# Edge coefficients made during the first attention pass and loaded by eight chunks in the message pass

## The edit

The preparation no longer gathers attributes or makes coefficients. In the first attention pass ScalarE loads the attributes of 24 edge columns at a time and makes the eleven simple coefficients, VectorE the two sums; the result, ordered by chunk and not by step, is stored, for 66 of the 78 groups. In the message pass SyncE loads the coefficients of eight chunks at a time into a ring beside the rows' ring, and looks ten chunks ahead instead of three. ScalarE copies 39 coefficients per step to PSUM, before the squares of that step, after the landing of the chunk; its wait for the sums of two steps earlier now stands behind the squares. The records of the steps are packed in fewer words.

```diff
             for k in range(NBLK):
-                for buf, tab in ((rows_d, "dst_t"), (rows_w, "ew_t"), (rows_a, "attr_t")):
+                for buf, tab in ((rows_d, "dst_t"), (rows_w, "ew_t")):
                     pool.indirect_dma_start(...)
...
-            for k in range(NBLK):
-                sp.wait_ge(coz, NCOEF * (k + 1))
-                sp.dma_start(env["coef_d"][:, cols, :], o_co[:, q, :, :]).then_inc(st[q], 16)
+            sp.wait_ge(rp, 1)
+            sp.dma_start(env["mrec_d"], mrec[:, :]).then_inc(mst, 16)
...
-                    for col, a, w in single:
-                        act.activation(o_co[:, k % 2, :, col], at(a), ACT.Copy, scale=w).then_inc(coz, 1)
...
 # first attention pass, ScalarE, at the end of each step of a group
+            def attributes(g):
+                if g < GC:
+                    act.dma_start(attr[:, g % 2, :, :], env["attr_p"][:, g, :, :]).then_inc(S["attr"][g % 2], 16)
+            def coefficients(g, ch):
+                if ch == 0:
+                    act.wait_ge(S["attr"][g % 2], 16 * (g // 2 + 1))
+                    if g >= 2:
+                        act.wait_ge(S["cst"][g % 2], 16 * (g // 2))
+                    for d, (_, _, (a, w)) in enumerate(double):
+                        act.activation(second[:, d, :], attr[:, g % 2, a, :], ACT.Copy, scale=w).then_inc(S["c2"], 1)
+                for col, a, w in single[2 * ch:2 * ch + 2]:
+                    act.activation(coef[:, g % 2, :, col], attr[:, g % 2, a, :], ACT.Copy, scale=w).then_inc(S["c1"], 1)
+                if ch == NCH - 1:
+                    ...
+                    act.dma_start(env["coef_d"][:, g * T:(g + 1) * T, :], coef[:, g % 2, :, :]).then_inc(S["cst"][g % 2], 16)
+                    attributes(g + 2)
 # first attention pass, VectorE, at the sixth step of a group
+            def two_terms(g):
+                dve.wait_ge(S["c2"], len(double) * (g + 1))
+                for d, (col, (a, w), _) in enumerate(double):
+                    dve.scalar_tensor_tensor(out=coef[:, g % 2, :, col], in0=attr[:, g % 2, a, :], scalar=w, in1=second[:, d, :],
+                                             op0=ALU.mult, op1=ALU.add).then_inc(S["cd"], 1)
...
 # message pass, SyncE
+            def fetch(sp, half):
+                q, n = half % 2, min(HALF, NT - half * HALF) * C
+                sp.dma_start(co[:, q * HALF * C:q * HALF * C + n, :],
+                             env["coef_d"][:, half * HALF * C:half * HALF * C + n, :]).then_inc(cl[q], 16)
-            relay(nc, sp, S, L, NT, idx, env["src_p"], lastr, freed)
+            relay(nc, sp, S, L, NT, idx, env["src_p"], lastr, freed, HALF + 2, fetch, cl)
...
 # message pass, ScalarE
-                act.activation(co_ps[:, q, 0:T * NCOEF], co[:, q, :, :].rearrange("p t k -> p (t k)"),
-                               ACT.Copy).then_inc(cs, 1)
                 for ch in range(chunks):
                     _, chunk, first = record(act, mybir.EngineType.Activation, m, q, ch)
+                    landed(act, chunk)
                     if n or ch >= 2:
-                        act.wait_ge(ag, done(*back(m, q, ch)[:2], NCH, back(m, q, ch)[2]))
+                        bm, bq, bc = back(m, q, ch)
+                        act.wait_ge(rd, done(bm, bq, NCH, bc))
+                    act.activation(co_ps[:, ch % 2, 0:C * NCOEF],
+                                   co[:, bass.ds(first, C), :].rearrange("p r k -> p (r k)"), ACT.Copy).then_inc(cs, 1)
+                    if n or ch >= 2:
+                        act.wait_ge(a0, done(bm, bq, NCH, bc))
                     for r in range(C):
                         ... Square ...
-                    landed(act, chunk)
+                    if n or ch >= 2:
+                        act.wait_ge(ag, done(bm, bq, NCH, bc))
                     for r in range(C):
-                        act.activation(vals[:, ch % 2, r, 0:D], hv[...], ACT.Copy, scale=co[:, q, s, 12:13])
+                        act.activation(vals[:, ch % 2, r, 0:D], hv[...], ACT.Copy, scale=co[:, bass.ds(first + r, 1), 12])
...
 # message pass, VectorE
-                dve.wait_ge(cs, done(m, q, 1, 1))
                 for ch in range(chunks):
                     landed(dve, chunk)
+                    dve.wait_ge(cs, done(m, q, NCH, ch + 1))
```

More of the change, by code:

```diff
@@ L42 @@
 AHEAD = 3
+HALF = RING // 2
 REC = 3
@@ L76, in ring_groups, with coef_groups @@
     return ceil_div(nt, RING)
+def coef_groups(nt):
+    return ceil_div(nt * C, T)
 def coef_column(k, i):
@@ L134, in wigner_112, with build @@
     return r / np.linalg.norm(r)
-def build(nc, x_p, src_p, dst_t, dlast, ew_t, attr_t, weights, out):
+def build(nc, x_p, src_p, dst_t, dlast, ew_t, attr_p, weights, out):
     n_rows = x_p.shape[0]
@@ L142, in build @@
     SP = NBLK * P * C
-    assert NT + NBE <= MASK and n_rows == NBE * P and dst_t.shape[0] == NT + 1 and G >= 6 and NBE >= 4 and NT >= 6 * RING
+    assert NT + NBE <= MASK and n_rows == NBE * P and dst_t.shape[0] == NT + 1 and G >= max(6, coef_groups(NT) + 2) and NBE >= 4 and NT >= 6 * RING
     def scratch(name, shape, dt):
         return nc.dram_tensor(name, shape, dt, kind="Internal").ap()
-    coef_d = scratch("slot_coef", (P, SP, NCOEF), F32)
+    coef_d = scratch("chunk_coef", (P, coef_groups(NT) * T, NCOEF), F32)
     rec_d = scratch("step_records", (REC, NBLK, P), F32)
+    mrec_d = scratch("message_records", (1, NBLK * P), I32)
     kv_d = [scratch(f"kv{l}", (NBE * P, 2 * D), F32) for l in range(2)]
@@ L193, in step_tables @@
     dlr, wr, rec, lastr = env["dlr"], env["wr"], env["rec"], env["lastr"]
[L194 to L197, removed]
     R = C * P
@@ L226, in step_tables @@
         rows_w = sb("rows_w", [P, 2, R])
-        rows_a = sb("rows_a", [P, 2, 9 * R])
         rows_df = sb("rows_df", [P, R])
         rows_dl = sb("rows_dl", [P, R])
-        o_at = sb("o_at", [P, 9, P, C])
-        second = sb("second", [P, N_TWO, R])
-        o_co = sb("o_co", [P, 2, P * C, NCOEF])
+        mrec = sb("mrec", [1, NBLK * P], I32)
         ps = [c.enter_context(nc.psum_tensor(f"pt{i}", [P, 4, P], F32)) for i in range(3)]
-        pa = [c.enter_context(nc.psum_tensor(f"pa{i}", [P, 4, P], F32)) for i in range(4)]
+        pw = [c.enter_context(nc.psum_tensor(f"pw{i}", [P, 4, P], F32)) for i in range(3)]
         consts = sem("pre_consts"); consts0 = sem("pre_consts0"); dl_in = sem("pre_last"); cd = sem("pre_calc")
@@ L239, in step_tables @@
         rf = sem("pre_rowsf"); tr = sem("pre_tr"); ev = sem("pre_ev")
-        atc = sem("pre_attr"); coz = sem("pre_coef"); tw = sem("pre_two")
-        st = [sem(f"pre_store{q}") for q in range(2)]
+        mst = sem("pre_store"); ew = sem("pre_w")
         block = c.enter_context(nc.Block())
@@ L244, in step_tables @@
         B_READY = 18 + NBLK
[L247 to L251, removed]
         @block.gpsimd
@@ L281, in _ @@
                     .then_inc(bin_, 16)
-            for k in range(NBLK):
-                q = k % 2
-                cols = slice(k * R, (k + 1) * R)
-                sp.wait_ge(coz, NCOEF * (k + 1))
-                sp.dma_start(env["coef_d"][:, cols, :], o_co[:, q, :, :]).then_inc(st[q], 16)
-            for q in range(2):
-                sp.wait_ge(st[q], 16 * ((NBLK + 1 - q) // 2))
+            sp.wait_ge(rp, 1)
+            sp.dma_start(env["mrec_d"], mrec[:, :]).then_inc(mst, 16)
+            sp.wait_ge(mst, 16)
         @block.tensor
@@ L302, in _ @@
                     if n >= C:
-                        pe.wait_ge(ev, 2 * (n - C + 1))
-                    if n >= 2:
-                        pe.wait_ge(atc, 3 * (n - 1))
+                        pe.wait_ge(ev, n - C + 1)
+                        pe.wait_ge(ew, n - C + 1)
                     e = slice(r * P, (r + 1) * P)
                     pe.transpose(ps[r][:, 1, :], rows_dl[:, e], ident[:, :])
[L308 to L312, removed]
+                    pe.transpose(pw[r][:, 0, :], rows_w[:, q, e], ident[:, :]).then_inc(tr, 1)
         @block.scalar
@@ L317, in _ @@
                 k, r = n // C, n % C
+                here = slice(k * R, (k + 1) * R)
                 act.wait_ge(tr, n + 1)
[L319 to L328, removed]
-                    for col, a, w in single:
-                        act.activation(o_co[:, k % 2, :, col], at(a), ACT.Copy, scale=w).then_inc(coz, 1)
+                act.activation(wr[:, here].rearrange("p (n r) -> p n r", r=C)[:, :, r], pw[r][:, 0, :], ACT.Copy).then_inc(ew, 1)
         @block.vector
@@ L373, in _ @@
                 dve.tensor_copy(b_rows[:, w, :], ps[0][0:NBLK, w, :]).then_inc(br, 1)
-            two = 0
             for k in range(NBLK):
                 q = k % 2
-                dve.wait_ge(gat[q], 48 * (k // 2 + 1))
+                dve.wait_ge(gat[q], 32 * (k // 2 + 1))
                 if k:
@@ L388, in _ @@
                     dve.tensor_copy(dlr[:, here].rearrange("p (n r) -> p n r", r=C)[:, :, r], ps[r][:, 1, :]).then_inc(ev, 1)
[L389 to L402, removed]
```

(96 more changed lines are left out.)

20 lines of the change are left out of this document (10 added, 10 removed).

## The computation

```python
h = relu(layernorm(x))
x = x + attention(attention(h))     # two transformer convolutions, 4 heads of 32, softmax over the edges of a target
h = relu(layernorm(x))
# tensor product of h[src] (32 scalars, 32 vectors) with the edge's 9 attributes (1 + 3 + 5), summed by target
for k, (i1, i2, io) in enumerate(instructions):         # five of them, 3j symbols W3J[k], weights w0..w4
    seg = einsum('uvw,ijk,eui,evj->ewk', w[k], W3J[k], h[src], edge_attr, ...) * norm[k]
out = x + segment_sum(seg, dst) / sqrt(10)
```

## Baseline

| what | value |
| --- | --- |
| median of three runs | 6757.03 us (6754.56 to 6761.21) |
| profiled execution | 6753.87 us, span 6752.2 us |
| busy, VectorE / GpSimd / TensorE / ScalarE | 5912.7 / 4565.0 / 4447.8 / 3504.4 us |
| gathers of the attention passes, first start to last start | 252.1 to 4397.7 us |
| gathers of the message pass, first start to last start | 4624.7 to 6574.7 us |
| landing of a store of coefficients in the preparation | 7.7 us (median of five) |

### Profiler output for the unedited kernel

One profiled execution on the slowest core, in us unless ns is written; L12 is line 12 of the kernel. 1 busy time (PEld: TensorE's weight loads), 2 busy tenths in 40 slices (PEclk: granted clock), 3 DMA queues, 4 the chain that ended last, 5 costly groups with the idle time before them and its releaser, 6 DMA issues. The chain is left out here.

```text
span 6752.2 us, 132880 instructions
## 1 busy us (share of the span) xinstructions
PE 4447.8 (66%) x26486; PEld 3313.5 (49%) x26486; DVE 5912.7 (88%) x16168; ACT 3504.4 (52%) x11229; POOL 4565.0 (68%) x4814
## 2 busy tenths in 40 slices
PE   4666666777777666666677777733556666666668
PEld 3455555655666545555566666621233333333336
DVE  4678888999999867888889999978889999999996
ACT  5333344444444223334444444446677777777775
POOL 2477777777777157777777777715777777777770
PEclk7799999999999978899999999967999999999999
DMA  5433333333333343333333333333222222222222
GB/s 204 146 107 106 107 107 107 107 107 107 107 107 106 91 132 107 107 106 107 107 106 107 107 106 107 107 99 97 60 60 60 61 60 61 61 61 61 61 59 78
DMA packets 311508, 650.66 MB, mean 96 GB/s; under 512 B 94408, under 2 KB 169687, under 8 KB 309450
## 3 DMA queue, kind: packets, MB, share of 16 engines
q0 software_dynamic: 217104, 581.09, 30.3%
q1 hardware_dynamic: 82394, 48.94, 2.5%
q10 hardware_dynamic: 11232, 12.47, 0.7%
HBM read 571.58 MB, written 70.59 MB: 95 GB/s over the span
## 5 line engine op out<-in xcount | busy, mean ns | idle before, releaser
L828 POOL DMA_INDIRECT e_kv<-kv,e_idx x3126 | 2962.1, 948 | 966.6 <-issue 902.6
L1458 PE MATMUL m_agg<-m_vals,m_oh 128*128 128x352 f32 x3708 | 1257.1, 476 | 916.6 <-DVE m_vals L1515 916.5
L828 POOL DMA_INDIRECT m_hv<-h_planar,m_idx x1563 | 1474.9, 944 | 483.6 <-issue 460.2
L991 PE MATMUL e_agg<-e_vals,e_ohf 128*128 128x136 f32 x7488 | 1234.9, 304 | 472.7 <-DVE e_vals L1146 427.2
L1458 PEld LDWEIGHTS m_agg<-m_vals,m_oh 128*128 128x128 f32 x3708 | 660.2, 191 | 1513.1 <-issue 1251.8
L991 PEld LDWEIGHTS e_agg<-e_vals,e_ohf 128*128 128x128 f32 x7488 | 1011.9, 200 | 652.2 <-ACT e_vals L1058 414.7
L1069 ACT ACTIVATE e_qw<-e_q_ps 128x12 f32<-128x12 f32 x1248 | 239.4, 192 | 2003.1 <-DVE e_prod L1129 1989.5
L981 PE MATMUL e_q_ps<-qtab,e_ohT 128*128 x7488 | 1137.2, 292 | 24.3 <-ACT e_ohT L1044 23.7
L981 PEld LDWEIGHTS e_q_ps<-qtab,e_ohT 128*128 128x128 f32 x7488 | 1021.2, 204 | 37.9 <-issue 37.0
L1129 DVE TENSOR_TENSOR e_prod<-e_kv,e_q_ps 128x384 f32<-128x384 f32 x1248 | 679.5, 544 | 340.5 <-SPq L799 288.2
L970 PE MATMUL e_ohT_ps<-ident_b,e_oh 128*128 128x128 bf16 x3744 | 444.4, 230 | 726.5 <-DVE e_oh L1114 723.7
(11 more groups left out here) (182 smaller groups left out, 5806.8 us busy)
## 6 DMA issues: line engine op xcount, KB each, us to landing
e_kv<-kv,e_idx POOLq DMA_INDIRECT x3126
kv<-n_kvs POOLq DMA_DIRECT2D x28, 896.0 KB, 4.9
m_hv<-h_planar,m_idx POOLq DMA_INDIRECT x1563
n_xin<-x_p SPq DMA_DIRECT2D x28, 448.0 KB, 4.2
skip<-n_kvs POOLq DMA_DIRECT2D x28, 448.0 KB, 5.6
n_sin<-skip SPq DMA_DIRECT2D x28, 448.0 KB, 4.9
slot_coef<-o_co SPq DMA_DIRECT2D x5, 2496.0 KB, 7.7
m_co<-slot_coef ACTq DMA_DIRECT2D x78, 156.0 KB
```

The source lines that it names most:

```text
L828: pool.indirect_dma_start(out=ring[:, s, :], out_offset=None, in_=table, in_offset=bass.IndirectOffsetOnAxis(ap=idx[:, q * RING * C + s:q ...
L991: last = pe.matmul(agg[:, ch % 2, 0:OW], ohf[:, ch % 2, r, :], vals[:, ch % 2, r, :], start=(r == 0), stop=(r == C - 1))
L1458: last = pe.matmul(agg[:, ch % 2, 0:MW], oh[:, ch % 2, r, :], vals[:, ch % 2, r, :], start=(r == 0), stop=(r == C - 1))
```

## Timing with the edit

New time over old: 0.9924, so faster.

The changed kernel took 6704.66 us (median of four runs, 6703.57 to 6706.7), beside 6758.75 us for the kernel before (6754.56 to 6761.21): the ratio is 0.9924, with a 95% interval of 0.9911 to 0.9936. It is 54 us faster.

The account below looks back on a forecast made before the run. Bounds: the preparation alone before a barrier, then GpSimd's gathers, one per 1.25 us, until VectorE is full late in the passes. Sum: 6757 - 58 + 6 + 1 = 6706 us, range 6691 to 6723.

Parts of the forecast that it names:

- Preparation, forecast 58 us: Preparation before the barrier: without attribute loads, copies and stores it ends near 42 us, not near 100 us; 58 us off.
- the estimate of what stays: Preparation: about 17 us to first rows, five rounds at 4 to 5 us, 3 us of records; end near 42 us.
- First attention pass, forecast 6 us more: VectorE's two small operations per group are free until about 1600 us; some 16 later groups with coefficients add 6 us.
- Message pass, forecast 1 us more for starts: Message pass: ScalarE stays under VectorE and runs further ahead, gathers hide the copy after a landing; plus 1 us for starts.
- The rival: Message pass: VectorE's first product waits 0.25 us in some 300 full steps; 75 us more, 6781 us; slower had chance 0.03.

## Review

### Why the prediction was right, and where its terms were not

The prediction was 6706 us, the measured time 6704.66 us. The main cause was named rightly: the preparation ran alone in front of a barrier, and the attribute part of it went. With that part alone left out of the kernel before, it took 6702.76 us beside 6757.06 us, 54.3 us less, which is the whole gain; the preparation ended at 36.7 us, and at 99.8 us with it. In the changed kernel it ended at 36.4 us. In the same comparison the changed kernel with one copy moved took 6704.21 us, so the rest of the change adds up to less than the scatter. The hit to within 2 us is luck in part: the preparation gave 5.4 us more than forecast and the first attention pass took 3.3 us less, and the second attention pass, for which the sum had no term, took 8.3 us.

- *Preparation, forecast 58 us, measured 63.4 us.* The step that was mis-sized is the estimate of what stays: five rounds at 4 to 5 us each after 17 us, to an end near 42 us. The end was at 36.4 us: the first rows were there at 16.1 us, and the rounds started 3.1, 4.4, 2.8 and 4.3 us apart, as only every second one waited for its gather. What was seen rightly is that the stores' landing was part of the time before: the last one was issued at 92.1 us and the node phase began at 99.8 us.
- *First attention pass, forecast 6 us more.* It was 2.7 us longer in the trace (2019.7 against 2017.0 us). Where the coefficients were not made at all, it was 2016.6 us, 4.0 us shorter than in the kernel of the same comparison that makes them. The size of VectorE's work was right, two operations of 191 ns per group. That it is free early was right too: at step 432 of the 624 (78 groups of eight) of a pass, those with and without it are within 1 us of each other. What was too large is the price late. VectorE is nearly full there, but it didn't bound the pass: the gathers of this pass spanned 1955.9 us in both kernels, so none was held up on the whole, and the 2.7 us stand behind the last one.
- *Second attention pass, no term in the sum, measured 8.3 us more* (2025.6 against 2017.3 us). This was missed. It isn't the longer decoding on TensorE: with TensorE reading a step's block from a word of its own again the time was 6697.15 us, and from the packed word 6696.55 us, both with no coefficients made. It isn't the coefficients alone: without them the pass was still 2021.5 us. The kernel before without its attribute work, whose passes hold the same instructions as before, had passes of 2022.7 and 2020.7 us, so the two together gave back 9 us there as well. All of it arises after step 432 of 624, where VectorE is nearly full. There VectorE was busy for 535.5 us in the changed kernel and 534.8 us before, with equally many instructions, in 561.9 and 553.9 us: it was idle longer, freed rows later, and the gathers spanned 1960.0 us and not 1955.9 us. Why it was idle longer stays open: the same two kernels with three added memsets at VectorE's start did not tell the layout of a build from the length of the preparation.
- *Node phase 0, no term in the sum, measured 2.5 us more.* The first gather waited 0.9 us longer for its indices, 9.67 against 8.78 us. The new loads of attributes beside them are not shown to be the cause: with them left out it still waited 9.4 us, and the phase took 155.0 us. The rest was not traced to a cause either.
- *Message pass, forecast 1 us more for starts, measured 1.0 us less.* The copy of 39 columns was forecast at 0.21 us and took 196 ns; ScalarE went from 237.83 to 247.26 us busy in 300 us, under VectorE's 300.00 us. The rival, a VectorE that waits for the copy in each full step, did not happen: its idle time before the first product was 87.1 us and had been 88.5 us. The reason given was that ScalarE runs further ahead since its squares no longer wait for TensorE. The traces bear it out: the squares had waited 344.5 us for TensorE in the pass and did not afterwards; late in the pass they started 2.2 us before the step's first product on VectorE and had started 0.8 us before it, and the copy was done 2.2 us before that product, which reads it. That the pass would have been longer with the old wait was not tested. That the gathers' pace hides a copy after a landing holds too, and it hides more than that: with the copy behind the squares, so that early in the pass the product started 1.2 us behind the landing, the kernel took 6704.21 us, with 86.9 us of idle time. Late, that copy was still 1.3 us ahead.

The Trainium skill, page "ScalarE: Activation LUTs", section "Step-by-step: what each stage is for", says that ScalarE writes faster to PSUM than to SBUF. The trace agrees as far as it goes: 39 columns to PSUM took 196 ns, and 24 columns to SBUF took 213 ns written side by side and 233 ns written 13 words apart. The longer copy took less; as the lengths differ, the two are no clean pair.

The Trainium skill, page "Perfetto Trace Analysis", section "DMA Instruction — SWDGE (GPSIMD)", says that the recorded span of such a transfer ends with the last descriptor written, not with the data. The trace agrees: the first gather of weights started at 12.99 us, was recorded for 0.99 us, and released VectorE only at 16.06 us.

### What to carry to other kernels

Work that stands alone between barriers costs its full length, and the same work spread over a stage that another engine paces costs almost nothing: here 63 us went and, in the pass that took it over, 3 to 4 us came back, in its last third, where the receiving engine was nearly full. (Another 8 us came back in the next pass, for a reason that stays open.) Where a stage is paced by arrivals, a delay of constant length between arrival and first use shifts the steps and does not stretch them, as the copy behind the squares showed, so the order of two instructions there need not be argued about. Read stage lengths off each trace before putting a remainder of some microseconds down to an edit.

### What was not expected of the hardware

The same work of an attention pass took from 2016.4 to 2025.6 us in profiled executions of kernels that differ elsewhere, and up to 2029.1 us with the three memsets in the changed kernel. In all but that last kernel the passes are within 1 us of the first one of the kernel before at step 432 of 624 and part behind it, where VectorE is nearly full. The gathers spanned 1955.8 to 1957.1 us in eleven of sixteen attention passes and 1959.7 to 1964.8 us in the other five, the longest ones. In three of these the engine that seemed to set the pace was held up by the one behind it. In the two of the changed kernel with the memsets the gathers were slower by themselves too, 1.254 us apart (median) and not 1.251 us.
